# Attention step of a transformer layer: the value matmuls moved behind both score pairs in TensorE's order

### What does this kernel compute?

```python
q = _rope(q); k = _rope(k)                       # 16 heads of 16, K and V repeated 4 times
scores = jnp.einsum('bhtd,bhsd->bhts', q, k) / scale
scores = jnp.where(causal, scores, -jnp.inf)
probs = jax.nn.softmax(scores, axis=-1)          # exp(s - max), divided by the row's sum
attn = jnp.einsum('bhts,bhsd->bhtd', probs, v)
```

### What does the change do?

The table of three entries is walked in order in every step; after each entry the step's maximum units are issued until the entry's share of them is reached. For four units the order was S0 M V M S1 M M (S0, S1: the scores of a pair, two matmuls; M: one maximum unit; V: the 4 value matmuls of the step two back). It becomes S0 M S1 M M V M.

```diff
-ORDER = ((0, 0.35), (VALUES, 0.6), (1, 1.0))
+ORDER = ((0, 0.35), (1, 0.7), (VALUES, 1.0))
```

### What did one profiled run look like?

The page is one execution under the profiler, slowest core; times in us unless marked ns, Lnnn a source line. Parts: engine busy times, 40 slices in busy tenths (PEclk is TensorE's granted clock), DMA queues, the critical chain, the costliest instruction groups (busy, mean ns, idle before and its releaser), DMA issues. The chain is left out here.

```text
span 3443.8 us, 66602 instructions
## 1 busy us (share of the span) xinstructions
PE 2610.2 (76%) x23052; PEld 1293.0 (38%) x23052; DVE 2441.1 (71%) x5951; ACT 1895.4 (55%) x3061; POOL 1614.3 (47%) x1655
## 2 busy tenths in 40 slices
PE   5899997589999777579988776748998867766620
PEld 3222335332223456432222256633222335655610
DVE  7889956778986646688987366677898734665644
ACT  4467774436777436545766635643676653664620
POOL 5243535513323420324577650042567756717866
PEclk8789998868999899868999999976899988998965
DMA  1333343101100337411234326620124442979963
GB/s 61 129 111 133 113 161 135 55 12 39 50 36 36 135 123 215 135 39 57 83 64 64 78 118 193 202 90 32 71 86 62 58 155 94 300 225 248 270 185 117
DMA packets 241984, 393.64 MB, mean 114 GB/s; under 512 B 20976, under 2 KB 207600, under 8 KB 238576
## 3 DMA queue, kind: packets, MB, share of 16 engines
q1 hardware_dynamic: 173488, 263.50, 22.9%
q0 software_dynamic: 68160, 125.88, 14.7%
HBM read 201.08 MB, written 187.70 MB: 113 GB/s over the span
## 5 line engine op out<-in xcount | busy, mean ns | idle before, releaser
L779 DVE TENSOR_REDUCE mxp<-mx 128x1 f32<-128x512 f32 (+3 forms) x2560 | 1390.1, 602 | 241.8 <-PE mx L582 118.1
L684 ACT ACTIVATE pt<-sc 128x1024 f32<-128x1024 f32 (+3 forms) x1280 | 1095.3, 895 | 632.4 <-PE sc L604 625.9
L578 PE MATMUL mx<-ks,qs 48*128 48x512 f16 (+3 forms) x2560 | 835.5, 389 | 88.5 <-DVE mxp L779 57.2
L619 PE MATMUL pv<-pt,vs 128*32 128x512 f32 (+3 forms) x5120 | 650.3, 582 | 50.7 <-POOL pt L755 47.6
L604 PE MATMUL sc<-qs,ks 50*128 50x512 f16 (+3 forms) x2560 | 620.2, 367 | 53.7 <-ACT pt L684 36.2
L755 POOL TENSOR_SCALAR_AFFINE_SELECT pt<-pt 128x512 f32<-128x512 f32 x256 | 170.1, 689 | 844.3 <-ACT pt L684 844.3
L578 PEld LDWEIGHTS mx<-ks,qs 48*128 48x128 f16 x2560 | 210.3, 96 | 808.7 <-DVE mxp L779 725.7
L1244 PE MATMUL px<-id,attn 128*128 128x128 f16 x2048 | 146.5, 229 | 236.6 <-ACT xt L1287 171.1
L740 POOL DMA_INDIRECT acc<-y_slots,slot x192 | 296.9, 1546 | 56.6 <-issue 56.3
L731 POOL DMA_INDIRECT x_slots<-x_row,slot x288 | 277.9, 965 | 84.2 <-issue 84.2
L582 PE MATMUL mx<-fut,idb 64*128 64x128 bf16 (+1 forms) x2048 | 267.6, 224 | 0.0
(11 more groups left out here) (165 smaller groups left out, 3823.6 us busy)
## 6 DMA issues: line engine op xcount, KB each, us to landing
attn<-x_slots SPq DMA_DIRECT2D x128, 576.0 KB, 4.6
y_slots<-ys SPq DMA_DIRECT2D x128, 512.0 KB, 5.5
x_slots<-empty SPq DMA_DIRECT2D x64, 576.0 KB, 4.7
w_all<-w_dram SPq DMA_DIRECT2D x16, 2304.0 KB, 19.8
w_dram<-w_out POOLq DMA_DIRECT2D x12, 768.0 KB, 4.0
xs<-xt SPq DMA_DIRECT2D x16, 512.0 KB, 4.2
xin<-x SPq DMA_DIRECT2D x16, 512.0 KB, 6.1
acc_dram<-x SPq DMA_DIRECT2D x4, 2048.0 KB, 6.2
```

What stands on the lines that cost most here:

```text
L578: mm = nc.tensor.matmul(mx[at % NMX][:, 0:w], qs[lo:lo + M_ROW, q0:q0 + P], ks[lo:lo + M_ROW, kcol(c) + c0:kcol(c) + c0 + w], start=True, ...
L619: mm = nc.tensor.matmul(pv[32 * h:32 * h + 32, r:CH], vs[:, QGR[c], j, :], pt[k % NP][:, h, r:CH], start=(j == 0), stop=(k in ends), tile_ ...
L684: nc.scalar.activation(pt[k % NP][:, 2 * pair:2 * pair + 2, r:CH], sc[at % NSC][:, :, 0:CH - r], ACT.Exp, scale=DH ** -0.5).then_inc(s_ex, 1)
L779: nc.vector.reduce_max(mxp[c % 2][:, piece, col:col + 1], mx[at % NMX][:, 0:w], AX.X).then_inc(s_red, 1)
```

### What were the times without the change?

| what | value |
|---|---|
| median of the runs | 3446.69 us |
| profiled execution: its own time, its span | 3445.53 us, 3443.8 us |
| mean granted TensorE clock | 0.874 |
| busy, share of span | PE 76%, DVE 71%, ACT 55%, POOL 47% |
| attention, stretch 280 to 470 us, clock 0.99 | PE 175.88, DVE 172.93, ACT 138.71, POOL 84.67 of 190 us |
| attention and what precedes it, 60 to 280 us, clock 0.81 | PE 193.79, DVE 189.25, ACT 116.96, POOL 72.34 of 220 us |
| one full-width step at clock near 1 (value matmuls starting at 258.11 and at 260.68 us) | 2.57 us |

### What was expected?

The prediction took TensorE and VectorE as nearly level in attention, with no work added or removed. From 3447 us it added 35 us for chunk-end stalls and subtracted 15 us of mask waits: 3467 us, range 3425 to 3505 us.

### Did it help?

The edit cost 1.6% of the run time.

The changed kernel is slower. Its median is 3502.45 us (4 runs, 3484.77 to 3508.43) against 3445.37 us of the kernel before (4 runs); the ratio, estimated over the single runs, is 1.0155, with a 95% interval of 1.0118 to 1.0191 (the quotient of the two medians is 1.0166). The profiled execution took 3496.57 us, with a span of 3494.8 us and a mean granted TensorE clock of 0.863, where the kernel before had 3443.8 us and 0.874.

The account below looks back on a forecast made before the run.

Parts of the forecast that it names:

- The pace of a step is kept: Attention steps between chunk ends: VectorE is fed almost as before, so TensorE's 57.2 us of waits for it stay.
- The stall: Chunk ends: late copy delays the second exponential, stalling TensorE 0.6 to 1.1 us at 60 boundaries; partly hidden, 35 us taken.
- The gain from later value matmuls: Value matmuls about 1 us later give GpSimd's mask more time; 15 of the 47.6 us of mask waits saved.
- ordinary score waits: TensorE's waits for scores' buffers, 36.2 us before the change: said to hold no large gain.
- The way to the other side: Chunk-end stall swallowed by VectorE's backlog, about 40 us of mask and score waits saved: 3410 us; over 0.3% faster, chance 0.22.

### Why was the prediction right in its direction and short in its size?

**The main cause.** The change makes the kernel 1.55% slower because it puts ScalarE's copy of the finished chunk in the way. In each chunk's second step that copy waits for the old chunk's last value matmuls, which the change moved to the step's end, and the second exponential waits behind the copy; the third step, in which the new chunk's value matmuls begin, now asks for the buffer of that exponential early. It waits for it at 48 of the 60 chunk ends, 37.9 us in all, where it waited at none before. At one such end TensorE stands idle for 0.80 us, the granted clock then falls to 0.50, and a step's value matmuls take 1.94 instead of 1.07 us. The 60 third steps, one in each of these chunks and each taken from its first scores on TensorE to the next step's, took 286.5 us together instead of 221.0. With the copy moved behind the second exponential, and nothing else touched, the kernel took 3456.04 us, ratio 1.0022 (0.9996 to 1.0047): no loss clear of noise is left. With the new order in the second step alone it took 3458.25 us (1.0012), with the second and third 3522.05 us (1.0196).

**The pace of a step is kept.** The prediction said that VectorE is fed almost as before and that TensorE's waits for it stay at 57.2 us. They were 55.1 us, and the median full-width step at the full clock took 2.50 us before and 2.49 us after. Right.

**The stall.** The prediction took 0.6 to 1.1 us at each of 60 chunk ends, partly hidden, 35 us in all. The trace has the wait at 48 of them, 37.9 us in all, one of them 0.80 us; TensorE's idle time in the third steps rose by 44.8 - 15.2 = 29.6 us. With the copy moved out of the way the score waits were 58.2 - 22.7 = 35.5 us shorter. The path and the length of the stall were right; its price was not (see the clock, below).

**The gain from later value matmuls.** The prediction subtracted 15 us, since value matmuls that come about 1 us later wait less for GpSimd, and said that the ordinary score waits hold no large gain. The mask waits fell from 47.6 to 26.6 us. The 384 steps from a chunk's fifth on took 36.6 us less (1047.9 to 1011.4 us); in them the mask waits fell by 19.3 us and the score waits by 15.1 us (20.4 to 5.3). The term was right in kind and too small. That the kernel with the copy behind the second exponential (3456.04 us) and the one with the old order in the second step alone (3462.44 us, ratio 1.0043, 1.0025 to 1.0060) are not faster than before is no sign against it: their steps from the fifth on took 28.1 and 35.5 us less, but their third steps took 29.6 and 51.5 us more, with 35.9 and 58.4 us more of half clock.

**The clock was left out.** This is the term that the sum lacked: it priced a stall by its own length. The median rose by 57 us, though, and in the trace the rise is busy time: +56.5 us with the same 23052 matmuls, while TensorE's idle time fell by 5.5 us. Time at half clock rose from 868 to 958 us, worth at most 45 us, since at most half of such time is lost to the clock. In the third steps alone the time rose by 65.5 us: 29.6 us is idle time and the other 35.9 us is busy time, for which the 77.9 us more of half clock, worth at most 39 us, are enough. The remaining 192 steps (the first, second and fourth of a chunk, and each sequence's first chunk) rose by 24.6 us, with 40.9 us more of half clock. So against the forecast of +35 and -15 us stand 65.5 + 24.6 = 90 us of loss and 36.6 us of gain. The Trainium skill, "TensorE: Matmul & The Clock Gate", section "A second HAM failure mode: psum-queue depth-cycling", tells of a kernel whose TensorE goes idle for short moments between groups of matmuls, often enough for the clock to go up and down. The trace agrees in kind: 0.80 us of idle, then 0.50 from 291 to 294 us, and a clock that began to fall within 25 of the 60 third steps, against 5 before.

**Luck.** The median lies 2.5 us inside the stated range of 3425 to 3505 us, and two of the four runs, 3508.34 and 3508.43 us, lie above it. The forecast was as near as it was because both terms were too small, and their errors partly cancelled.

**What stays open.** Why the clock falls behind one chunk end and not behind another. With the copy moved behind the second exponential, where the wait came at 12 chunk ends and made 5.5 us in all, it still began to fall within 14 of the 60 third steps. Putting 192 matmuls where TensorE stood idle gave 3523.03 us (ratio 1.0200): it cost about 42 us of work for 24.4 us of waits saved, and the clock began to fall within 23 third steps, nearly as often as without. So it is shown that the wait for the late exponential makes the loss, and the half-clock time came with it in the traces; that idle time at just this place is what lowers the clock is not shown. The split into idle and busy time comes from one profiled execution of each kernel. Of the 56.5 us more of busy time at least 11 are more than the clock can account for, and their cause is open.

**The way to the other side** that was named, a stall swallowed by VectorE's backlog, did not happen at 48 of the 60 chunk ends, where the wait stood in the trace. The saving of about 40 us in mask and score waits that went with it did come, as 36.6 us in the steps from the fifth on, but it did not outweigh the chunk ends.

### What carries over to other kernels?

When work moves inside a pipelined step, follow what waits for it at the seams, where one tile ends and the next begins, and look two steps on: here the second step alone lost nothing clear of noise, the second and third together lost 2% (the third alone was not run). On a queue that runs in order, a short copy that waits holds up the long operation behind it; place it after whatever it doesn't depend on, but before the next user of its buffer needs it (in the old order the late copy cost 0.8%, in the new one it saved 1.3%). Price a TensorE stall with the granted clock behind it, and compare half-clock time before trusting a table of waits: here the waits cancelled to 1 us while the kernel lost 57. Sum the time by the step's place in its chunk as well: it set a loss of 65.5 us behind the chunk ends apart from a gain of 36.6 us elsewhere.

### What was not expected of the hardware?

A stall as short as 0.80 us stood ahead of a fall of the clock to 1.2 GHz. The same stall, 0.79 to 0.80 us, didn't always have the same end: with the new order in the second and third step alone, the value matmuls behind the stall that ended at 293.99 us took 1.07 us, those behind the one that ended at 365.09 us took 1.93 us, and the clock there stayed at 0.50 up to 374 us. So equal stalls differ in price.
